# A ViT tower block with soft mixture-of-experts: first operands in one block, far logits of two tiles from PSUM, a new order of the opening, token sums in the last pair

## The chip, the cores and the metric

The kernel runs on one core of a Trainium2 chip. The metric is the device time of one execution in microseconds. The kernel before takes 305.63 us (median of 3 runs, 305.3 to 305.95).

A core has five engines, each with its own queue of instructions: PE (TensorE, matmuls; its weight loads are shown apart as PEld), DVE (VectorE), ACT (ScalarE), POOL (GpSimd) and SP (SyncE, which issues the DMAs here). SBUF is the working memory, PSUM the small memory that PE writes to. Engines wait for one another on semaphores, and each engine works through its queue in order.

## The reference, cut to what matters

```python
h = tok(x, W, b)                                  # patches (8 x 64 tokens) of 768 values -> 192
h = h + attn(layernorm(h))                        # one head of 192, softmax over the 64 tokens
h = h + ffn(layernorm(h))                         # soft mixture of 32 experts with 32 slots each

def ffn(x):                                       # b=8, l=64, d=192, E=32, S=32, H=768
    xn   = l2norm(x);  phin = scale * l2norm(phi)
    logits = einsum('bld,des->bles', xn, phin)
    d_w  = softmax(logits, axis=-1)               # over the 32 slots of one expert
    c_w  = softmax(logits.reshape(b, l, E*S))     # over all 1024 slots
    slots = einsum('bld,bles->besd', xn, d_w)
    h    = gelu(einsum('besd,edh->besh', slots, w1) + b1)
    eo   = einsum('besh,ehd->besd', h, w2) + b2
    return einsum('bkd,blk->bld', eo.reshape(b, E*S, d), c_w)
```

Everything is float32. Products that need it are made of split numbers: a high part that is rounded to PE's fast format, and the low rest.

## The kernel before

**Tiling.** The 512 tokens are four tiles of 128 rows (two images each). The experts run one after the other, in pairs, and two pairs are a group of four, so there are 8 groups (`NG`). The work falls into an opening (tokens, attention, logits, the first slots), the expert stage, and a short end.

**The opening.** Per tile: `tok` multiplies the patches by the token weights in six steps (`PK`), `stats1`, `pow1` and `norm1` are the first layernorm, `t1` transposes, `keys`, `scores`, `exps`, `pT`, `vv`, `values` and `attend` are the attention, `residual`, `pow2`, `norm2`, `t2`, `xnT` and `xnT_lo` the second norm with the split of its transpose. `logits` makes two PSUM banks of 512 logits for each tile. The first 128 logits (the "near" ones, of group 0) are reduced and exponentiated at once (`less_near_max`, `near_exp`, `sums`, `first_dwn`). The other 896 (the "far" ones) are copied from PSUM to `pe_exp` in SBUF by ACT (`far_copy`, two copies a tile, L498), reduced to a maximum for each expert by DVE (`far_max`, L683), lessened by it (`less_far_max`, L691; POOL does tile 2 in `less_far`) and exponentiated (`far_exps`, L502). `slots_first` multiplies the normed tokens by the near weights; its sums are split by `slots_hi_first` on ACT (L440) and `slots_lo_first` on DVE (L618), first the columns of expert 0 in all four banks (part 0), then the other three experts' (part 1). `w1_first` and `w2_first` on POOL make the low parts of the weights of experts 0 and 1, after `w1_split` and `w2_split` of ACT have made the high parts. `gelu_table` loads ACT's table for the Gelu (L509).

**The order of the opening.** Each engine has a table in its code: every stage with a number for each tile. `turns` sorts them by the number, and that is the order of the engine's queue. The numbers set nothing but the order.

**DMA.** SP issues the token weights with the bias (`wtokT` into `eog`, 672 KB), the patches of tiles 0 and 1, the attention weights, tile 2, phi, tile 3, the weights of experts 0 to 3 (two transfers each, 1155 KB) and b2. Before its data comes, PE runs `WARM_UP` matmuls of ones.

**The expert stage.** `f1_pair` makes the hidden rows of two experts: for the first all products with the 128 first rows of d (`full_rows(0)`, high weight by high x, high by low, low by high, column tile by column tile), then those with the 64 others (`half_rows`), then `full_rows(1)` of the second. `f2` multiplies by w2, in two halves of 128 rows (`r`), from the high and low parts of the gelu (`h_split` on DVE, L591 and L594). ACT copies the second half of each f2 bank to `eol` (L531), DVE adds (L790) into `eot`, and SP sends that to `eog`. `f2` of the pair's second expert uses a bank again that such an add has to have read, so it waits on `eo_add`. `combine` (L1087) sums the experts of one group into Y, `output_bias` (L1115) adds b2 by the weights' sums.

**The token sums.** `totals` on DVE (L758 to L765, eight instructions) makes the sums of the softmax over all slots. In the last group it stands in the first pair (u == 0), after the two `h_split`. PE transposes its result (`sum_transposes`, L1099) between the two halves of the second expert's f2 of that pair, and ACT copies it to `gateT`.

## Time and profile before

| what | value |
|---|---|
| time, median of 3 runs | 305.63 us (305.3 to 305.95) |
| time of the profiled execution | 305.52 us |
| its span | 303.7 us |
| PE / PEld busy | 97% / 92% |
| DVE, ACT, POOL busy | 82%, 73%, 25% |
| DMA | 48.5 MB, mean 160 GB/s |

The span is the stretch from the first to the last instruction that the profiler recorded; 1.8 us of the execution's time lie around it. PE is busy nearly throughout, so the share of an engine in the chain that ended last, and the few waits of PE, say more than the busy shares.

In the page's 40 slices (7.6 us each), PE shows 9 everywhere but in the first slice and the ones that hold the token sums and the end:

```
PE   7999999999999999999999999999999999998995
DVE  0568998989798979887988889897979797969751
ACT  1379689969686969586968696878688767877740
POOL 1274568035003500340033202230124003500000
```

### The profile page before, as it was taken

The numbers are of one execution on the slowest core, as the hardware profiler recorded it, in microseconds if no ns is written. First come the engines' busy times: TensorE is split into PE (matmuls) and PEld (weight loads), VectorE is DVE, ScalarE is ACT, GpSimd is POOL, SyncE is SP. The second block draws the span as 40 slices with busy tenths as digits, with TensorE's granted clock in tenths as the row PEclk, the third lists the DMA queues.
The fourth block names the chain that finished last, engine by engine and source line by source line (L and its number), as shares of the span: only waits on it lengthen the run. The fifth ranks groups of instructions, "written<-read, shape, count | busy, mean of one in ns | idle before, by whom it ended". The sixth has DMA issues, their size and how long they took to land.

```text
span 303.7 us, 7603 instructions
## 1 busy us (share of the span) xinstructions
PE 295.3 (97%) x2604; PEld 279.1 (92%) x2604; DVE 247.7 (82%) x437; ACT 221.3 (73%) x486; POOL 74.8 (25%) x111
## 2 busy tenths in 40 slices
PE   7999999999999999999999999999999999998995
PEld 7998678899999999999999999999999999998993
DVE  0568998989798979887988889897979797969751
ACT  1379689969686969586968696878688767877740
POOL 1274568035003500340033202230124003500000
PEclk9999999999999999999999999999999999999998
DMA  7992000828180847076616653474438352910112
GB/s 252 376 411 78 0 2 0 311 65 317 43 312 8 278 136 293 20 231 186 237 74 182 233 189 122 128 266 149 183 71 319 108 230 57 325 35 12 41 41 65
DMA packets 20430, 48.50 MB, mean 160 GB/s; under 512 B 2266, under 2 KB 11452, under 8 KB 20412
## 3 DMA queue, kind: packets, MB, share of 16 engines
q1 hardware_dynamic: 20412, 48.26, 46.4%
q8 instruction: 11, 0.18, 0.3%
q14 instruction: 7, 0.06, 0.1%
HBM read 41.56 MB, written 0.39 MB: 138 GB/s over the span
## 4 chain that ended last, share of the span: by engine, by line
PE 83%; DVE 7%; ACT 6%; DMA 2%; issue 1%; SPq 0%; DVEq 0%; ACTq 0%
PE R L1071 24%; PE R L1010 22%; PE R L1026 11%; PE R L1072 11%; PE R L969 5%; PE Y L1087 4%; PE R L860 3%; DMA pe_exp<-xT_dram 2%; ACT hf L418 1%; PE R L1107 1%; DVE mE L683 1%; DVE hl L594 1%; DVE pe_exp L691 1%; ACT w2s L405 1%; ACT pe_exp L502 1%
## 5 line engine op out<-in xcount | busy, mean ns | idle before, releaser
L1071 PE MATMUL R<-w2s,hh 128*128 128x384 f32 x384 | 112.8, 362 | 1.5 <-DVE eot L790 1.2
L418 ACT ACTIVATE hf<-R,raw 128x256 f32<-128x256 f32 x192 | 73.8, 495 | 31.6 <-PE R L1026 25.8
L1072 PE MATMUL R<-w2s,hl 128*128 128x192 f32 x384 | 96.1, 250 | 0.0
L1071 PEld LDWEIGHTS R<-w2s,hh 128*128 128x128 f32 x384 | 72.2, 188 | 3.1 <-DVE eot L790 1.7
L1072 PEld LDWEIGHTS R<-w2s,hl 128*128 128x128 f32 x384 | 73.4, 191 | 0.0
L594 DVE TENSOR_TENSOR hl<-hf,hh 128x512 fp32r<-128x512 f32 x96 | 64.3, 698 | 3.3
L1010 PE MATMUL R<-xABh,w1h 128*128 128x256 f32 x192 | 56.4, 294 | 0.0
L1010 PE MATMUL R<-xABl,w1h 128*128 128x256 f32 x192 | 54.2, 282 | 0.0
L1010 PE MATMUL R<-xABh,w1l 128*128 128x256 f32 x192 | 54.2, 282 | 0.0
L316 POOL TENSOR_TENSOR dwn<-pe_exp,rE 128x128 f32 (+1 forms) x32 | 20.0, 649 | 127.0 <-DVE rE L717 125.4
L591 DVE CAST hh<-hf 128x512 fp32r<-128x512 f32 x64 | 28.7, 449 | 22.8 <-ACT hf L418 22.6
L581 DVE TENSOR_TENSOR w2s<-raw,w2s 128x1152 fp32r<-128x1152 f32 x30 | 40.2, 1339 | 3.9 <-ACT w2s L405 3.8
L576 DVE TENSOR_TENSOR w1l<-raw,w1h 128x1152 fp32r<-128x1152 f32 x30 | 41.9, 1396 | 0.0
L316 POOL TENSOR_TENSOR cws<-pe_exp,tE 128x128 f32 (+1 forms) x32 | 30.1, 968 | 38.8 <-PE R L1107 38.8
L1010 PEld LDWEIGHTS R<-xABh,w1h 128*128 128x128 f32 x192 | 36.5, 190 | 3.0 <-issue 1.7
L400 ACT ACTIVATE w1h<-raw 128x1152 fp32r<-128x1152 f32 x32 | 39.1, 1223 | 0.0
L531 ACT ACTIVATE eol<-R 128x192 f32<-128x192 f32 x64 | 23.7, 370 | 20.8 <-PE R L1072 20.8
L405 ACT ACTIVATE w2s<-raw 128x1152 fp32r<-128x1152 f32 x32 | 38.2, 1193 | 0.0
L1010 PEld LDWEIGHTS R<-xABl,w1h 128*128 128x128 f32 x192 | 36.7, 191 | 0.0
L1010 PEld LDWEIGHTS R<-xABh,w1l 128*128 128x128 f32 x192 | 36.6, 191 | 0.0
L1026 PE MATMUL R<-xCh,w1h 64*128 64x256 f32 x192 | 28.9, 297 | 0.5 <-issue 0.5
L1026 PE MATMUL R<-xCl,w1h 64*128 64x256 f32 x192 | 27.2, 279 | 0.0
(187 smaller groups left out, 436.0 us busy)
## 6 DMA issues: line engine op xcount, KB each, us to landing
raw<-wts_dram SPq DMA_DIRECT2D x32, 579.0 KB, 5.3
raw<-wts_dram SPq DMA_DIRECT2D x32, 576.0 KB, 4.0
eog<-eot SPq DMA_DIRECT2D x56, 96.0 KB, 3.3
pe_exp<-xT_dram SPq DMA_DIRECT2D x4, 384.0 KB, 6.1
phi_in_rows<-phi_dram SPq DMA_DIRECT2D x1, 768.5 KB, 7.6
phi_in_rows<-eot SPq DMA_DIRECT2D x8, 96.0 KB, 2.8
eog<-wtokT_dram SPq DMA_DIRECT2D x1, 672.0 KB, 4.8
wat<-wattnA_dram SPq DMA_DIRECT2D x1, 193.0 KB
```

The source lines that it names most:

```text
L316: return nc.gpsimd.tensor_tensor(dst[:, t, :].rearrange("p (e s) -> p e s", s=S), pe_exp[:, t, bass.ds(j * GC, GC)].rearrange("p (e s) -> ...
L400: nc.scalar.activation(w1h[:, par, :], raw[:, slot, 0:W1], ACT.Copy).then_inc(w1_hi, 1)
L405: nc.scalar.activation(w2s[:, par, :, 0:D], raw[:, slot, W1:W1 + W2].rearrange("p (t d) -> p t d", t=HT), ACT.Copy).then_inc(w2_hi, 1)
L418: g = nc.scalar.activation(hf[:, at:at + ROWS], f1_bank_of(slot // 2, par, k)[:, m * ROWS:(m + 1) * ROWS], ACT.Gelu, bias=raw[:, slot, W1 ...
L576: nc.vector.tensor_tensor(w1l[:, par, :], raw[:, slot, 0:W1], w1h[:, par, :].bitcast(F32), ALU.subtract).then_inc(w1_lo, 1)
L581: nc.vector.tensor_tensor(w2s[:, par, :, D:2 * D], raw[:, slot, W1:W1 + W2].rearrange("p (t d) -> p t d", t=HT), w2s[:, par, :, 0:D].bitca ...
L591: nc.vector.tensor_copy(hh[:, par, 2 * k:2 * k + 2, :], hidden(par, k)).then_inc(h_hi, 1)
L594: nc.vector.tensor_tensor(hl[:, par, 2 * k:2 * k + 2, :], hidden(par, k), hh[:, par, 2 * k:2 * k + 2, :].bitcast(F32), ALU.subtract).then_ ...
L1010: y = mm(tile_of(second, t), w[:, second, c], x[:, slot, :], start=(not second and p == 0 and t % 2 == 0), stop=(second == 1 and p == 2), ...
L1026: y = mm(tile_of(second, t), w[rows, second, c], x[rows, slot, :], start=(second == 1 and p == 0 and t in BANK_FIRST), stop=(second == 0 a ...
L1071: mm(bank[:, 0:2 * D], hh[:, par, t, rows], w2s[:, par, t, :], start=(t == 0), stop=False)
L1072: x = mm(bank[:, 0:D], hl[:, par, t, rows], w2s[:, par, t, 0:D], start=False, stop=(t == HT - 1))
```

## The change

Six things are changed.

1. The token weights, the patches of tile 0 and the bias are one array (`firstT`), cut by pairs of the six steps and sent in three transfers of 320, 320 and 416 KB into the buffer of expert 3's weights. `tok(0)` waits for each piece as it comes to it. The weights of expert 3 are loaded after `tok` of all tiles.
2. `WARM_UP` goes from 11 matmuls to 6, `FILL` (matmuls of ones between the first slots and the first expert) from 5 to 3.
3. The far logits of tiles 0 and 1 are not copied: `far_max` and `less_far_max` read them in PSUM. Four of the eight copies of ACT go; what waited for them waits for `far_sub`.
4. All four tables have new numbers, and so a new order.
5. In the first pair the high products of expert 0 come first (`first_rows`, which starts at `sl_hi` and waits for `sl_lo` only for the last six), and its f2 (`f2_first`) takes the steps as the parts of the gelu are ready, in both halves.
6. `totals`, `sum_transposes` and the copy to `gateT` move from the first pair of the last group to the second (u == 1), with the transposes in bank 2. There f2 of the second expert uses banks 0 and 1 and does not wait for `eo_add`.

```diff
-WARM_UP = 11
+WARM_UP = 6
+K_STEPS = 2
-FILL = 5
+FILL = 3
+SUM_BANK = 2
+FAR_COPIED = 2
...
-        def f2_bank_of(u, second, r):
-            return R[:, ((0, 1), (2, 0))[second][r] if u == 0 else 3 + r, :]
+        def f2_bank_of(u, second, r, last=False):
+            if u == 0:
+                return R[:, ((0, 1), (2, 0))[second][r], :]
+            return R[:, r if last and second else 3 + r, :]
...
-            sp.dma_start(eog[:, 0:PK + 1, :], wtokT).then_inc(wtok_in, 16)
-            tokens_in(0)
-            tokens_in(1)
+            for n, done in enumerate(first_in):
+                c = slice(K_STEPS * n * (D + P), K_STEPS * (n + 1) * (D + P) + D * (n == len(first_in) - 1))
+                sp.dma_start(raw[:, EG - 1, c], firstT[:, c]).then_inc(done, 16)
+            tokens_in(1)
...
+            sp.wait_ge(tok_mm, NT)
+            sp.wait_ge(ve_up, NT)
+            load(EG - 1, EG - 1)
...
-            turns((pow1, (8.7, 10.8, 12.6, 16.2,)), (phi_pow, (14.3,)), (pow2, (25.2, 26.4, 30.5, 33.5,)),
+            turns((pow1, (8.1, 10.2, 15.3, 15.8,)), (phi_pow, (13.4,)), (pow2, (23.2, 26.6, 29.3, 33.2,)),
...
-                    if last and u == 0:
-                        act.wait_ge(gT_mm, 1)
-                        nc.scalar.activation(gateT[:, :], R[0:3 * E, 4, :], ACT.Copy).then_inc(gT_up, 1)
                     if more:
                         w2_split(a + 2, 0, nxt, grp)
                     low_copy(1, 0)
+                    if last and u == 1:
+                        act.wait_ge(gT_mm, 1)
+                        nc.scalar.activation(gateT[:, :], R[0:3 * E, SUM_BANK, :], ACT.Copy).then_inc(gT_up, 1)
                     low_copy(1, 1)
...
+            def far_logits(t):
+                if t < FAR_COPIED:
+                    return by_expert((Y, R)[t][:, 0:2, :].rearrange("p a n -> p (a n)"), EG, E)
+                return by_expert(pe_exp[:, t, :], EG, E)
+
             def far_max(t):
-                dve.wait_ge(far_cp, 2 * t + 2)
-                nc.vector.tensor_reduce(mE[:, t, EG:], by_expert(pe_exp[:, t, :], EG, E), AX.X, ALU.max).then_inc(far_mx, 1)
+                if t < FAR_COPIED:
+                    dve.wait_ge(lg_mm, 2 * t + 2)
+                else:
+                    dve.wait_ge(far_cp, 2 * (t - FAR_COPIED) + 2)
+                nc.vector.tensor_reduce(mE[:, t, EG:], far_logits(t), AX.X, ALU.max).then_inc(far_mx, 1)
...
-                    if u == 0 and last:
+                    if u == 1 and last:
                         totals()
...
+                def first_rows():
+                    for high in (True, False):
+                        if not high:
+                            pe.wait_ge(sl_lo, 2)
+                        for t in range(HT):
+                            c = slice(P * t, P * t + P)
+                            for w, x in ((w1h, xABh), (w1l, xABh)) if high else ((w1h, xABl),):
+                                mm(tile_of(0, t), w[:, 0, c], x[:, 0, :], start=(high and w is w1h and t % 2 == 0),
+                                   stop=False, skip_group_check=True)
...
-                    pe.wait_ge(sl_lo, 2 if first else j * 4 + 4 + MORE)
-                elif last_group:
-                    pe.wait_ge(gT_up, 1)
-                full_rows(0)
+                    pe.wait_ge(*((sl_hi, 2) if first else (sl_lo, j * 4 + 4 + MORE)))
+                first_rows() if first else full_rows(0)
...
-                if second and not (u == 0 and r == 0):
+                if second and not (r == 0 if u == 0 else last):
...
-                    f2(a + 1, u, 1, 0)
-                    if u == 0 and last:
+                    f2(a + 1, u, 1, 0, last)
+                    if u == 1 and last:
                         sum_transposes()
-                    f2(a + 1, u, 1, 1)
+                    f2(a + 1, u, 1, 1, last)
```

What the new order does to DVE's queue is shown at three places. The first is the opening where the attention of tile 0 comes back: `hh<-Y` is the low part of phi, the four instructions from `h<-R,arec,h` on are `residual` of a tile, `arec` is `prob_sums`, `xnp` is `norm2`. Before:

```order
L743 TENSOR_TENSOR hh<-Y,hh 128x512 x2
L652 SCALAR_TENSOR_TENSOR h<-R,arec,h 128x192
L654 BN_STATS st<-h 128x6
L655 BN_AGGR mv<-st 128x2
L656 TENSOR_SCALAR pw<-mv 128x1
L652 SCALAR_TENSOR_TENSOR h<-R,arec,h 128x192
L654 BN_STATS st<-h 128x6
L655 BN_AGGR mv<-st 128x2
L656 TENSOR_SCALAR pw<-mv 128x1
L645 RECIPROCAL arec<-asum 128x1
L661 TENSOR_SCALAR xnp<-h,mv,pwr 128x192 x2
```

The same place in the changed kernel, where `nmx<-R` is `score_max` of tile 2:

```order
L765 TENSOR_TENSOR hh<-Y,hh 128x512 x2
L666 SCALAR_TENSOR_TENSOR h<-R,arec,h 128x192
L668 BN_STATS st<-h 128x6
L669 BN_AGGR mv<-st 128x2
L670 TENSOR_SCALAR pw<-mv 128x1
L675 TENSOR_SCALAR xnp<-h,mv,pwr 128x192
L659 RECIPROCAL arec<-asum 128x1
L654 TENSOR_REDUCE nmx<-R 64x1 x2
L666 SCALAR_TENSOR_TENSOR h<-R,arec,h 128x192
```

`norm2` of tile 0 now stands directly behind the first `residual`, and `prob_sums(1)` and `score_max(2)`, which stood ahead of it, behind that.

The second place is the end of DVE's opening: `mE<-pe_exp` is `far_max`, `pe_exp<-...,mE 128x896` is `less_far_max`, `xABl` and `xCl` are `slots_lo_first`, of part 0 with 128 columns and of part 1 with 384. Before:

```order
L691 TENSOR_TENSOR pe_exp<-pe_exp,mE 128x896
L683 TENSOR_REDUCE mE<-pe_exp 128x28
L618 TENSOR_TENSOR xABl<-Y,xABh 128x128 x2
L618 TENSOR_TENSOR xCl<-R,xCh 128x128 x2
L683 TENSOR_REDUCE mE<-pe_exp 128x28
L691 TENSOR_TENSOR pe_exp<-pe_exp,mE 128x896
L698 TENSOR_REDUCE nM<-mE 128x4
L699 TENSOR_TENSOR tE<-mE,nM 128x128
L618 TENSOR_TENSOR xCl<-R,xCh 128x384 x2
L618 TENSOR_TENSOR xABl<-Y,xABh 128x384 x2
```

And in the changed kernel:

```order
L713 TENSOR_TENSOR pe_exp<-R,mE 128x896
L726 TENSOR_REDUCE sE<-pe_exp 128x4
L727 RECIPROCAL rE<-sE 128x4
L706 TENSOR_REDUCE mE<-pe_exp 128x28 x2
L632 TENSOR_TENSOR xABl<-Y,xABh 128x128 x2
L632 TENSOR_TENSOR xCl<-R,xCh 128x128 x2
L713 TENSOR_TENSOR pe_exp<-pe_exp,mE 128x896
L720 TENSOR_REDUCE nM<-mE 128x4
L721 TENSOR_TENSOR tE<-mE,nM 128x128
L632 TENSOR_TENSOR xCl<-R,xCh 128x384 x2
```

`far_max` of tile 3 now stands ahead of the first part of `slots_lo_first`, and `less_far_max` of tile 1 is read from PSUM (`R`).

The third place is the last group, first pair: `b2r` to `ru` is `totals`, `eot` the add that frees a bank for f2. Before:

```order
L594 TENSOR_TENSOR hl<-hf,hh 128x512 x2
L758 CAST b2r<-b2s 96x192
L759 TENSOR_TENSOR b2r<-b2s,b2r 32x192
L760 TENSOR_TENSOR uE<-sE,tE 128x128
L761 CAST uR<-uE 128x4x32
L762 TENSOR_TENSOR uR<-uE,uR 128x4x32
L763 CAST uR<-uE 128x4x32
L764 TENSOR_REDUCE uS<-uE 128x4
L765 RECIPROCAL ru<-uS 128x4
L576 TENSOR_TENSOR w1l<-raw,w1h 128x1152
L790 TENSOR_TENSOR eot<-R,eol 128x192
```

In the changed kernel the same eight stand at the end of the queue, in the last pair:

```order
L608 TENSOR_TENSOR hl<-hf,hh 128x512 x2
L780 CAST b2r<-b2s 96x192
L781 TENSOR_TENSOR b2r<-b2s,b2r 32x192
L782 TENSOR_TENSOR uE<-sE,tE 128x128
L783 CAST uR<-uE 128x4x32
L784 TENSOR_TENSOR uR<-uE,uR 128x4x32
L785 CAST uR<-uE 128x4x32
L786 TENSOR_REDUCE uS<-uE 128x4
L787 RECIPROCAL ru<-uS 128x4
L812 TENSOR_TENSOR eot<-R,eol 128x192 x4
L847 SCALAR_TENSOR_TENSOR xn<-Y,ru,h 128x192 x4
```

In the first pair `w1l` and `eot` now follow the `hl` row at once, and in the last pair the four adds stand behind the eight.

## Rows read from the trace of the kernel before

**Rows 1.** The page: busy us (share of the span) xinstructions.
```profile
PE 295.3 (97%) x2604; PEld 279.1 (92%) x2604; DVE 247.7 (82%) x437; ACT 221.3 (73%) x486; POOL 74.8 (25%) x111
```

**Rows 2.** Waits of PE, whole span: total us, times, longest us.
```profile
PE R L1071 <- DVE eot L790: 1.2, 1, 1.2
```

**Rows 3.** Timeline of SP and PE, opening: start us, us, instructions [idle before <-releaser].
```profile
1.20 0.90 SPq L239 DMA_DIRECT2D pe_exp<-xT_dram  x2
...
1.14 4.55 PE L835 MATMUL R<-ones 128*128 128x128 f32 x22 [1.14 <-POOL mhalf L289]
6.52 6.36 PE L860 MATMUL R<-eog,pe_exp 128*128 128x192 f32 x36 [0.83 <-DMA pe_exp<-xT_dram]
...
14.25 2.11 PE L860 MATMUL R<-eog,pe_exp 128*128 128x192 f32 x12
...
44.69 1.38 PE L956 MATMUL R<-ones 128*128 128x128 f32 x10
```

**Rows 4.** A stage of windows, PE alone: us, PE busy (x), granted clock, DMA share, GB/s.
```profile
4.00:5.00 1.00, 1.00 (x7) 1.00 0.98 333
```

**Rows 5.** The instructions of tile pe_exp up to 20 us: its DMAs' time to landing.
```profile
DMA to landing us min/median/max: 5.3/6.1/8.1
```

**Rows 6.** Timeline of DVE, first residual.
```profile
25.38 0.42 DVE L652 SCALAR_TENSOR_TENSOR h<-R,arec,h 128x192 f32<-128x192 f32 x1 [0.18 <-PE R L929]
```

**Rows 7.** Windows of DVE alone, 24.75 to 50 us, their sum.
```profile
sum 25.25, DVE 23.49; mean DVE 4.70
```

**Rows 8.** Timeline of POOL: the low part of expert 0's w1.
```profile
19.29 4.06 POOL L326 TENSOR_TENSOR w1l<-raw,w1h 128x192 fp32r<-128x192 f32 x6 [0.99 <-ACT w1h L400]
```

**Rows 9.** Timeline of DVE, end of the opening.
```profile
33.08 0.29 DVE L675 TENSOR_REDUCE mE<-Y 128x4 f32<-128x128 f32 x1
...
34.08 0.28 DVE L704 TENSOR_REDUCE sE<-pe_exp 128x4 f32<-128x128 f32 x1
...
44.92 0.49 DVE L618 TENSOR_TENSOR xABl<-Y,xABh 128x128 fp32r<-128x128 f32 x2 [0.19 <-ACT xABh L440]
...
45.80 1.09 DVE L683 TENSOR_REDUCE mE<-pe_exp 128x28 f32<-128x896 f32 x1
46.92 1.46 DVE L691 TENSOR_TENSOR pe_exp<-pe_exp,mE 128x896 f32<-128x896 f32 x1
```

**Rows 10.** Timeline of ACT, end of the opening.
```profile
45.25 0.51 ACT L498 ACTIVATE pe_exp<-R 128x384 f32<-128x384 f32 x1
45.70 0.93 ACT L440 ACTIVATE xCh<-R 128x384 fp32r<-128x384 f32 x2
...
48.41 0.96 ACT L502 ACTIVATE pe_exp<-pe_exp 128x896 f32<-128x896 f32 x1 [0.17 <-DVE pe_exp L691]
...
49.58 1.28 ACT L509 ACT_TABLE_LOAD   x1
```

**Rows 11.** Timeline of PE, first f2, where it waits for the gelu.
```profile
54.47 0.44 PE L1071 MATMUL R<-w2s,hh 128*128 128x384 f32 x1 [0.30 <-DVE hl L594]
```

**Rows 12.** Timeline of DVE, last group.
```profile
275.69 0.25 DVE L758 CAST b2r<-b2s 96x192 fp32r<-96x192 f32 x1
...
277.67 1.33 DVE L576 TENSOR_TENSOR w1l<-raw,w1h 128x1152 fp32r<-128x1152 f32 x1
278.92 0.35 DVE L790 TENSOR_TENSOR eot<-R,eol 128x192 f32<-128x192 f32 x1
...
291.24 0.35 DVE L790 TENSOR_TENSOR eot<-R,eol 128x192 f32<-128x192 f32 x1
```

**Rows 13.** Timeline of PE, last group.
```profile
277.51 0.60 PE L1099 MATMUL R<-ident,uR 128*96 128x128 f32 x4
279.32 0.44 PE L1071 MATMUL R<-w2s,hh 128*128 128x384 f32 x1 [1.22 <-DVE eot L790]
...
281.12 0.30 PE L1010 MATMUL R<-xABh,w1h 128*128 128x256 f32 x1
...
295.29 1.52 PE L1087 MATMUL Y<-eog,cwT 128*64 128x192 f32 x16
```

More of the change, by code:

```diff
@@ L530, in low_copy @@
                         wait(act, eo_add, e * 2 + (r - 1))
-                        nc.scalar.activation(eol[:, r, :], f2_bank_of(u, second, r)[:, D:2 * D],
+                        nc.scalar.activation(eol[:, r, :], f2_bank_of(u, second, r, last)[:, D:2 * D],
                                              ACT.Copy).then_inc(eo_cp, 1)
@@ L765, in totals @@
                 nc.vector.reciprocal(ru[:, :], uS[:, :]).then_inc(gate_up, 1)
[L767 to L773 removed]
+            turns((fold_qk, (13.3,)), (phi_sums, (13.2,)), (stats1, (6.8, 9.0, 12.1, 14.3,)),
+                  (norm1, (8.7, 10.8, 16.3, 16.6,)), (score_max, (18.1, 19.8, 24.2, 27.6,)),
+                  (prob_sums, (19.5, 24.1, 27.2, 29.1,)), (residual, (21.9, 24.6, 28.0, 31.9,)),
+                  (norm2, (23.8, 27.3, 30.2, 33.9,)), (xnT_lo, (26.9, 29.9, 33.1, 35.8,)),
+                  (less_near_max, (29.2, 33.4, 35.3, 37.9,)), (sums, (30.5, 36.1, 37.5, 39.4,)),
+                  (far_max, (30.9, 36.5, 39.8, 40.8,)), (token_max, (43.6,)), (phi_lo, (20.6, 25.7,)),
+                  (slots_lo_first, (41.8, 44.1,)), (less_far_max, (34.2, 38.4, 42.6,)), (phi_scale, (15.4, 16.9,)))
             dve.wait_ge(far_exp, NT)
@@ L1073, in f2, with f2_first, step @@
                 x.then_inc(f2_bank, 1)
+            def f2_first():
+                pe.wait_ge(w2_lo, 1)
+                def step(t, r, high, low):
+                    bank = f2_bank_of(0, 0, r)
+                    rows = slice(P * r, P * r + P)
+                    if high:
+                        x = mm(bank[:, 0:2 * D], hh[:, 0, t, rows], w2s[:, 0, t, :], start=(t == 0), stop=False)
+                    if low:
+                        x = mm(bank[:, 0:D], hl[:, 0, t, rows], w2s[:, 0, t, 0:D], start=False, stop=(t == HT - 1))
+                    return x
+                pe.wait_ge(h_lo, 1)
+                for r in range(2):
+                    pe.wait_ge(gelu_bank, r + 1)
+                    for t in (0, 1):
+                        step(t, r, True, True)
+                pe.wait_ge(h_hi1, 1)
+                for r in range(2):
+                    for t in (2, 3):
+                        step(t, r, True, False)
+                pe.wait_ge(h_lo, 2)
+                for r in range(2):
+                    for t in (2, 3):
+                        step(t, r, False, True)
+                pe.wait_ge(h_lo, 3)
+                for r in range(2):
+                    for t in (4, 5):
+                        x = step(t, r, True, True)
+                    x.then_inc(f2_bank, 1)
             def combine(j, last):
@@ L1152 @@
     wtok = t("L0_tok_W").T.reshape(PK, P, D).transpose(1, 0, 2)
-    bias = np.broadcast_to(t("L0_tok_b"), (P, 1, D))
+    first = np.concatenate([wtok, x[0]], axis=2).reshape(P, PK * (D + P))
+    bias = np.broadcast_to(t("L0_tok_b"), (P, D))
     phi = t("L0_ffn_phi").reshape(D, PT, P).transpose(2, 1, 0).reshape(P, PT * D)
@@ L1168 @@
     arrays = {
-        "xT": x,
-        "wtokT": np.concatenate([wtok, bias], axis=1),
+        "xT": x[1:],
+        "firstT": np.concatenate([first, bias], axis=1),
         "wattnA": attn[:P],
```

108 lines of the change are left out of this document (55 added, 53 removed).

## The prediction, made before the changed kernel ran

> **What bounds the kernel now.** I read the page first. PE is busy for 295.3 of 303.7 us of span and DVE for 82% [rows 1], so only what ends PE's idle time, or makes its queue longer or shorter, can move the end. The waits of PE over the whole span come next: the longest by far is one of 1.2 us in a matmul of f2 for the add `eot` of DVE [rows 2]; the reader is to see that it occurs once, in the last group [rows 13]. Then the timelines. The expert stage between them has no wait of PE, so the change can gain or lose in two places: before the first f2, and around the token sums. In the opening PE waits 0.83 us for the patches at 6.52 [rows 3] and then works on almost without a gap, though not on what is needed first. From the first residual at 25.38 [rows 6] DVE takes over: it is busy for 23.49 of the 25.25 us up to 50 us [rows 7]. At the end of the opening ACT is the last: its far exponentials end in the table load at 49.58, and the first gelu can start only behind it [rows 10]. PE, which has begun with the first expert, stands at 54.47 for the first expert's gelu parts [rows 11]. So the opening is worth what ACT's table load gains, and not what PE's first matmul gains.
>
> **The change, part by part.**
>
> *The first block.* The same 1056 KB (672 of weights and bias, 384 of patches) have to come before `tok(0)` can end. Before, PE began only with the last byte, at 6.52, and took 12 passes (two for each matmul) of 6.36/36 = 0.177 us, 2.1 us in all: end at 8.6 [rows 3]. Now eight of the twelve can run while the last piece comes. If it lands when the patches did (6.5), four passes are left, 0.7 us: end at 7.2, a gain of 1.4. A third issue of SP costs about 0.45 us (0.90 for two [rows 3]) and may take some of that; the bounds are 0 and 1.6. What is late next is the data: `tok(3)` ran at 14.25 [rows 3], its transfer was the slowest of the four, 8.1 us [rows 5], and it was issued near 5.4, so it landed at about 13.5. Its place among the bytes is the same. The gain at `tok(3)` is so at most 14.25 − 13.5 = 0.75.
>
> *The order of the opening.* Before the attention of tile 0 PE now does three things fewer: `scores(2)` (4 passes), `vv(1)` (4) and `pT(1)` (1). At 0.12 us for a pass of 128 columns (1.38 us for the 10 of the filler [rows 3]) and 0.17 for 192 that is 4 × 0.12 + 4 × 0.17 + 0.12 = 1.3 us. With the 0.75 the first residual starts some 2.0 us earlier, at 23.4 instead of 25.38 [rows 6]. DVE then has the same instructions to do plus the two groups moved behind it (`prob_sums(1)`, `score_max(2)`, an estimate of 0.65 us from a 0.28 us reduce [rows 9] and what they take in start and wait), and it now waits twice: `norm2(0)` stands directly behind `residual(0)` and needs POOL's power first (an estimate of 0.7, from the small instructions on both engines), and `norm2(1)` needs a power that stands behind `w1_first(0)` on POOL, 4.06 us long [rows 8], which costs 0 to 0.7. Against that stand the 25.25 − 23.49 = 1.76 us in which DVE idled [rows 7], most of which go since its inputs are earlier. I take these as even: DVE keeps its 2.0 us to the last subtraction of the opening.
>
> *Far logits from PSUM.* DVE's reduce of 128 logits takes 0.29 us from PSUM and 0.28 from SBUF [rows 9], so `far_max` costs the same; I cost it at nothing. ACT loses four copies of about 0.5 us each [rows 10], which it made while it waited for others anyway: nothing by itself. PSUM is held longer: `slots_first` now waits for the subtraction of tile 0, and the first expert for tile 1's. Both stand well ahead of `far_max(2)` in DVE's queue, and `slots_first` needs the near sums of tile 3 anyway, so nothing; if that cover is gone, the cost is one subtraction, 1.46 at most [rows 9].
>
> *End of the opening.* `far_max(3)`, 1.1 us [rows 9], now stands ahead of part 0 of `slots_lo_first`. ACT's part 1 copies (45.70) need that part. So ACT has 2.0 − 1.1 = 0.9 us of DVE's gain there. It also loses the 0.17 us it waited for `less_far_max(3)` [rows 10], which now stands directly behind, and has no copy of tile 3 (45.25) between any more. The table load gains 0.9 + 0.17 and a little: I take 1.2 us; bounds 0.3 (DVE's waits at `norm2` cost 0.9 more than the idle time that goes) and 2.0 (all of DVE's gain).
>
> *First pair.* `first_rows` starts at the high parts of the slots and no longer needs the low ones, and `FILL` is two matmuls, four passes, 0.5 us shorter. PE gets to its waits earlier by that, but the f2 waits for the gelu, whose chain gains 1.2. `f2_first` takes away the wait of 0.30 at 54.47 [rows 11]; DVE's add that f2 of the second expert needs is behind the same chain, so PE is held there again. Nothing above the 1.2. `w2_first(0)` now lies late on POOL, behind `less_far`: by ACT's gain it ends some 2 us before the first f2. If it did not, PE would stand.
>
> *Token sums.* In the first pair PE's queue goes from 277.51 to 279.32 without an f2 matmul: transposes and the wait for the add [rows 13]. `totals` held that add: it took DVE from 275.69 to 277.67, 1.98 us, and then the split and the start of the add took 278.92 − 277.67 = 1.25 [rows 12]. Without it the add starts at 275.69 + 1.25 = 276.94 and ends at 277.29, 0.2 us before PE asks for it. So all 1.81 us go. In the last pair the four transposes come back: 4 × 0.12 = 0.48 us. Is `totals` ready there? DVE ended its splits at 291.24 [rows 12]; with totals behind them, 293.2. PE is done with the first half of f2 there at 295.29 − 1.8 = 293.5 (one half takes 281.12 − 279.32 = 1.80 [rows 13]). It is ready, by 0.3 us. The adds that totals delays, to 293.2, feed transfers needed at the last combine, over 3 us later; the banks of f2 no longer wait for them. Net −1.81 + 0.48 = −1.33 us, bounds −1.8 (transposes hidden) and −0.9.
>
> *Sum.* −1.2 − 1.33 = −2.5 us, against the execution profiled (305.52 us, 1.8 more than its span): 303.0. Its time is 0.1 us from the median of the runs, so I leave that.
>
> **A rule against it: the warm-up.** The 22 passes of ones before the data took 4.55 us, about 0.2 each, while the 10 passes of the filler, the same shape, took 1.38, about 0.12 [rows 3]. PE ran the first ones at the lower of its two levels (1.2 GHz) and `tok(0)` at the higher (2.4 GHz), though the granted clock is printed as 1.00 there too [rows 4]. With 12 passes the warm-up ends near 1.14 + 12 × 0.2 = 3.6 us, and PE idles until the first piece. The Trainium skill says of this ("TensorE: Matmul & The Clock Gate", Part 1: The HAM clock gate) that the throttled state is the default and activity releases it. By that page the shorter warm-up may leave `tok(0)` slow. The sum above goes by the rows, at 0.177 a pass; what the slow level would make is the second rival.
>
> **Rivals.**
>
> *ACT and PE keep up with DVE.* If `far_max(3)` is not what ACT waits for, the whole 2.0 us arrive: 305.5 − 2.0 − 1.3 = 302.2. For it: `slots_hi_first` can start earlier; against: part 1 of it needs both low parts of the slots.
>
> *The start gains nothing.* Were `tok(0)` at the low level, its 12 passes would take 3.8 us, which eats the 1.4; or the wait for `w1_first(0)` on POOL holds `norm2(1)` for all of its 4.06 us. Then the opening gains 0 to 0.6 and the time is 305.5 − 0.3 − 1.3 = 303.9. For it: the gap between the warm-up and the first piece, and DVE at 93% with no slack for a new wait. Against: the table load has reserve from 0.75 at `tok(3)`, as PE waits for data there in any case.
>
> *Slower.* If the clock stays low through the first three tiles and the fold between, 40 passes cost 0.16 us more each, 6.4 us. Less the 1.4 of the start, the 1.3 of the order and the 1.33 of the end: 305.5 + 2.4 = 307.9. It decides once more than 25 passes are slow. Against it: PE is busy from the first piece on, as it was in the 4.55 us after which it ran fast.
>
> *The gain at the sums moves instead of going*: if the add is ready only after 277.51, or totals late in the last pair, part of 1.33 stays, up to 1.0: 304.0.
>
> **How the numbers follow.** Forecast 0.58 (303.0, its own range 302.4 to 303.6); all of DVE's gain 0.13 (302.2); start gains nothing 0.16 (303.9); sums' gain moves 0.07 (304.0); slower 0.06 (307.9). The range 302.1 to 304.2 leaves out the slower case and the ends of two others. A measurement of this kernel tells about 0.2% (0.6 us) from no change. Faster by more, below 305.0: all cases but the slower one and a little of the two at 304: 0.91. Same 0.04, slower 0.05.
>
> **What would show it.** `tok(0)` ends near 7.2 and the first residual is near 23.4; the table load is at 48.4; the wait of 1.2 for `eot` in the last group is gone, with the transposes ahead of the last half f2. It is wrong if the passes of `tok(0)` take over 0.25 us, if DVE idles over a microsecond before `xnp` in the opening, or if PE shows a wait for `gate_up` or `eot` in the last group.

## The result, and the profile after

The changed kernel takes 304.35 us (median of 8 runs, 304.04 to 304.64), the kernel before 305.44 us beside it (8 runs, 305.03 to 305.95). The ratio is 0.9966, 95% interval 0.9956 to 0.9975: faster by 0.3%, about 1.1 us. Every execution compared here was a fast one. The forecast was 303.0 us with a range of 302.1 to 304.2; the time lies 0.15 us above that range. The profiled execution took 304.27 us with a span of 302.5 us, 1.2 us less than before's 303.7.

The page of the changed kernel, its first part (columns as in [rows 1]):

```profile
PE 293.7 (97%) x2590; PEld 277.5 (92%) x2590; DVE 248.2 (82%) x437; ACT 219.8 (73%) x482; POOL 75.4 (25%) x111
```

Its waits of PE over the whole span (total us, times, longest us), which answer to [rows 2]:

```profile
PE R L883 <- DMA raw<-firstT_dram: 0.8, 1, 0.8
PE R L1118 <- issue: 0.8, 1, 0.8
PE R L1106 <- DVE eot L812: 0.7, 1, 0.7
PE R L1106 <- DVE hl L608: 0.3, 1, 0.3
```

The wait of 1.2 us for `eot` is gone. A new one of 0.7 stands under the same name, and it isn't in the last group: it is in the first pair, as the timeline of PE there shows:

```profile
52.47 0.41 PE L1118 MATMUL R<-w2s,hh 128*128 128x384 f32 x1 [0.75 <-issue]
...
59.46 0.44 PE L1106 MATMUL R<-w2s,hh 128*128 128x384 f32 x1 [0.72 <-DVE eot L812]
```

L1118 is `f2_first`, whose wait for the split `h_lo` the trace puts down to issue; L1106 is `f2` of the second expert, which waits at 57.33 for a part of the split (0.26) and at 59.46 for the first add. Before, PE waited 0.30 us at f2 of this pair [rows 11]; now it waits 1.73 in all, so it comes to its f2 earlier and stands there.

The opening, timelines of PE and DVE (start us, us, instructions, idle time before and what ended it), which answer to [rows 3, 6]; L640 adds the bias ahead of the statistics of a tile, and the row at 16.04 is that of tile 3:

```profile
1.14 2.93 PE L857 MATMUL R<-ones 128*128 128x128 f32 x12 [1.14 <-POOL mhalf L303]
3.86 1.64 PE L883 MATMUL R<-raw 128*128 128x192 f32 x8
6.32 0.92 PE L883 MATMUL R<-raw 128*128 128x192 f32 x4 [0.81 <-DMA raw<-firstT_dram]
...
7.35 0.36 DVE L640 TENSOR_TENSOR h<-R,raw 128x192 f32<-128x192 f32 x1 [5.95 <-PE R L883]
...
16.04 0.36 DVE L640 TENSOR_TENSOR h<-R,raw 128x192 f32<-128x192 f32 x1 [0.83 <-PE R L883]
...
23.53 0.42 DVE L666 SCALAR_TENSOR_TENSOR h<-R,arec,h 128x192 f32<-128x192 f32 x1
...
25.41 0.64 DVE L675 TENSOR_SCALAR xnp<-h,mv,pwr 128x192 f32<-128x192 f32 x1 [0.67 <-POOL pwr L324]
```

Tile 3 in the kernel before:

```profile
16.40 0.36 DVE L626 TENSOR_TENSOR h<-R,eog 128x192 f32<-128x192 f32 x1 [0.61 <-PE R L860]
```

Eight of the twelve passes run while the last piece is under way, the first residual comes at 23.53, and `norm2(0)` waits 0.67 us for POOL's power. The end of the opening on ACT, which answers to [rows 10]:

```profile
44.92 0.92 ACT L454 ACTIVATE xCh<-R 128x384 fp32r<-128x384 f32 x2 [0.80 <-DVE xCl L632]
...
46.49 1.78 ACT L516 ACTIVATE pe_exp<-pe_exp 128x896 f32<-128x896 f32 x2
...
48.49 1.28 ACT L523 ACT_TABLE_LOAD   x1
```

The table load has gained 1.09 us (49.58 to 48.49). Up to here all is close to the forecast. Then the first pair, POOL and DVE:

```profile
45.41 8.02 POOL L348 TENSOR_TENSOR w2s<-raw,w2s 128x192 fp32r<-128x192 f32 x12
53.39 3.00 POOL L330 TENSOR_TENSOR cws<-pe_exp,tE 128x128 f32<-128x128 f32 x4
...
50.73 0.71 DVE L605 CAST hh<-hf 128x512 fp32r<-128x512 f32 x1 [1.86 <-ACT hf L432]
51.48 0.90 DVE L608 TENSOR_TENSOR hl<-hf,hh 128x512 fp32r<-128x512 f32 x1
52.29 0.75 DVE L605 CAST hh<-hf 128x512 fp32r<-128x512 f32 x1
52.96 1.82 DVE L608 TENSOR_TENSOR hl<-hf,hh 128x512 fp32r<-128x512 f32 x2
...
57.80 1.34 DVE L590 TENSOR_TENSOR w1l<-raw,w1h 128x1152 fp32r<-128x1152 f32 x1
59.07 0.34 DVE L812 TENSOR_TENSOR eot<-R,eol 128x192 f32<-128x192 f32 x1
```

And the same in the kernel before:

```profile
46.90 3.84 POOL L334 TENSOR_TENSOR w2s<-raw,w2s 128x192 fp32r<-128x192 f32 x6
50.70 1.47 POOL L316 TENSOR_TENSOR cws<-pe_exp,tE 128x128 f32<-128x128 f32 x4
...
51.81 0.64 DVE L591 CAST hh<-hf 128x512 fp32r<-128x512 f32 x1 [1.04 <-ACT hf L418]
...
57.64 1.35 DVE L576 TENSOR_TENSOR w1l<-raw,w1h 128x1152 fp32r<-128x1152 f32 x1
58.91 0.35 DVE L790 TENSOR_TENSOR eot<-R,eol 128x192 f32<-128x192 f32 x1
```

DVE begins the splits of the hidden rows at 50.73, 1.08 us earlier than before (51.81), and ends them at 57.80, 0.16 us later than before (57.64). They take 7.07 us instead of 5.83. For the first 5.66 of these POOL is at work beside them: on the last pieces of `w2_first(1)` until 53.4 and on the combine weights `cws` until 56.39. Before, POOL was done at 52.17, 0.36 us behind the start of the first cast. The first add is at 59.07; before, it was at 58.91. The whole gain of the opening is gone within these ten instructions.

The token sums in the last group, DVE and PE, which answer to [rows 12, 13]:

```profile
277.17 0.35 DVE L812 TENSOR_TENSOR eot<-R,eol 128x192 f32<-128x192 f32 x1
...
291.55 0.61 DVE L812 TENSOR_TENSOR eot<-R,eol 128x192 f32<-128x192 f32 x2
...
291.80 0.60 PE L1166 MATMUL R<-ident,uR 128*96 128x128 f32 x4
292.15 0.42 PE L1106 MATMUL R<-w2s,hh 128*128 128x384 f32 x1
...
294.01 1.52 PE L1154 MATMUL Y<-eog,cwT 128*64 128x192 f32 x16
```

PE waits for nothing there. From f2 of the first pair (59.46 against 59.32 before) to the combine (294.01 against 295.29 [rows 13]) it gained 1.42 us.

### The profile page after: what moved, and what is told of

Same layout as the page of the kernel before. It is cut to its first block, busy times and chain, and to the rows that moved or that the text cites. A ratio compares the mean times of both kernels' runs of the same rounds, so it can differ in the third digit from the quotient of the medians.

```text
span 302.5 us, 7574 instructions
## 1 busy us (share of the span) xinstructions
PE 293.7 (97%) x2590; PEld 277.5 (92%) x2590; DVE 248.2 (82%) x437; ACT 219.8 (73%) x482; POOL 75.4 (25%) x111
## 4 chain that ended last, share of the span: by engine, by line
PE 81%; DVE 10%; DMA 4%; ACT 2%; SPq 2%; issue 1%; POOL 0%; DVEq 0%; ACTq 0%
PE R L1106 24%; PE R L1035 22%; PE R L1062 12%; PE R L1107 11%; PE R L993 5%; PE Y L1154 3%; DMA pe_exp<-xT_dram 3%; DVE hl L608 1%; DVE mE L706 1%; PE R L1174 1%; DMA phi_in_rows<-eot 1%; DVE hh L605 1%; PE R L883 1%; DVE pe_exp L713 1%; DVE h L666 1%
## 5 line engine op out<-in xcount | busy, mean ns | idle before, releaser
L1106 PE MATMUL R<-w2s,hh 128*128 128x384 f32 x372 | 109.5, 362 | 1.0 <-DVE eot L812 0.7
L1107 PE MATMUL R<-w2s,hl 128*128 128x192 f32 x372 | 93.1, 250 | 0.0
L1106 PEld LDWEIGHTS R<-w2s,hh 128*128 128x128 f32 x372 | 69.9, 188 | 2.6 <-DVE eot L812 1.0
L1107 PEld LDWEIGHTS R<-w2s,hl 128*128 128x128 f32 x372 | 71.1, 191 | 0.0
L1035 PE MATMUL R<-xABh,w1h 128*128 128x256 f32 x186 | 54.6, 293 | 0.0
L1035 PE MATMUL R<-xABl,w1h 128*128 128x256 f32 x186 | 52.5, 282 | 0.0
L1035 PE MATMUL R<-xABh,w1l 128*128 128x256 f32 x186 | 52.5, 282 | 0.0
L605 DVE CAST hh<-hf 128x512 fp32r<-128x512 f32 x64 | 29.5, 461 | 23.6 <-ACT hf L432 23.4
L330 POOL TENSOR_TENSOR cws<-pe_exp,tE 128x128 f32 (+1 forms) x32 | 31.7, 1019 | 38.7 <-PE R L1174 38.7
L1035 PEld LDWEIGHTS R<-xABh,w1h 128*128 128x128 f32 x186 | 35.3, 190 | 3.0 <-issue 1.7
L1035 PEld LDWEIGHTS R<-xABl,w1h 128*128 128x128 f32 x186 | 35.5, 191 | 0.0
```

Of the source, the lines that this page charges most:

```text
L330: return nc.gpsimd.tensor_tensor(dst[:, t, :].rearrange("p (e s) -> p e s", s=S), pe_exp[:, t, bass.ds(j * GC, GC)].rearrange("p (e s) -> ...
L605: nc.vector.tensor_copy(hh[:, par, 2 * k:2 * k + 2, :], hidden(par, k)).then_inc(h_hi, 1)
L1035: y = mm(tile_of(second, t), w[:, second, c], x[:, slot, :], start=(not second and p == 0 and t % 2 == 0), stop=(second == 1 and p == 2), ...
L1106: mm(bank[:, 0:2 * D], hh[:, par, t, rows], w2s[:, par, t, :], start=(t == 0), stop=False)
L1107: x = mm(bank[:, 0:D], hl[:, par, t, rows], w2s[:, par, t, 0:D], start=False, stop=(t == HT - 1))
```

## The experiments

The kernel before took 305.43 us (17 runs) beside the first four experiments, 305.39 (17) beside the next four and 305.78 (29) beside the last four, and each ratio is to the runs beside it. The profiled executions differ in when their data came, by up to a microsecond, so I compare stretches within one execution: R is the start of the first residual, T of the table load, S of the first split of hidden rows, A of the first add `eot`. "Splits" is from S to the instruction of DVE behind the last one.

| kernel | time us | ratio (interval) | R | T | T − R | splits | A |
|---|---|---|---|---|---|---|---|
| before | 305.44 | 1 | 25.38 | 49.58 | 24.20 | 5.83 | 58.91 |
| changed | 304.35 | 0.9966 (0.9956–0.9975) | 23.53 | 48.49 | 24.96 | 7.07 | 59.07 |
| e1 sums only | 303.92 | 0.9945 (0.9929–0.9962) | 25.08 | 49.29 | 24.21 | 5.82 | 58.62 |
| e2 no sums | 306.33 | 1.0022 (1.0012–1.0033) | 23.98 | 48.97 | 24.99 | 7.04 | 59.51 |
| e3 w2 early | 303.22 | 0.9923 (0.9910–0.9937) | 23.55 | 48.54 | 24.99 | 5.85 | 57.88 |
| e4 before, w2 late | 306.66 | 1.0038 (1.0023–1.0052) | 24.76 | 48.80 | 24.04 | 7.23 | 59.54 |
| e5 cws held | 304.16 | 0.9951 (0.9937–0.9965) | 24.24 | 49.22 | 24.98 | 6.34 | 59.07 |
| e6 sum ahead | 303.07 | 0.9924 (0.9906–0.9943) | 23.75 | 48.72 | 24.97 | 5.89 | 56.84 |
| e7 late start | 303.70 | 0.9942 (0.9929–0.9955) | 23.62 | 48.60 | 24.98 | 5.84 | 57.94 |
| e8 all copied | 305.63 | 1.0010 (0.9999–1.0021) | 23.93 | 50.84 | 26.91 | 5.83 | 60.18 |
| e9 copied early | 304.50 | 0.9961 (0.9951–0.9972) | 24.49 | 50.35 | 25.86 | 5.83 | 59.69 |
| e10 PSUM alone | 305.57 | 0.9990 (0.9979–1.0001) | 25.82 | 49.84 | 24.02 | 5.83 | 59.17 |
| e11 block alone | 305.81 | 0.9999 (0.9987–1.0010) | 25.74 | 49.94 | 24.20 | 5.83 | 59.27 |
| e12 lo ahead | 302.24 | 0.9893 (0.9876–0.9911) | 23.41 | 47.97 | 24.56 | 5.89 | 56.10 |

My theory after the result (A): POOL's work beside DVE's splits stretches them and eats the opening's gain. Its rivals were that the opening's order never paid, and that the first pair was held by its weights or by PE.

### The two halves of the change (e1, e2)

e1 is the kernel before with `totals`, the transposes and the copy of `gateT` moved to the last pair; e2 is the changed kernel with these three put back.

```
- if u == 0 and last:        # e2: + and - the other way round
+ if u == 1 and last:
      totals()
```

> The kernel before with only the token sums moved to the last pair (item 6 of the change). Theory A, that all of the measured gain of 1.1 us is the token sums and the opening gave nothing: 1.2 to 1.4 us faster than before (ratio 0.9955 to 0.996), with the wait of PE for eot in the last group gone and the opening as before. Rival B, that the sums gave only a part and the opening the rest: 0.5 to 0.8 us faster.

> The changed kernel with the token sums back in the first pair of the last group; all else as changed. Theory A: the same as before within 0.3 us (ratio 0.999 to 1.001), since the opening brings its table load 1.1 us forward and gives all of it back by the first add of eot. Rival B: 0.3 to 0.6 us faster than before.

The sums alone give 1.5 us, more than the whole change; the forecast of 1.33 lies within the interval (0.0038 to 0.0071 of the time, 1.2 to 2.2 us). The opening without them costs 0.9 us (0.4 to 1.0 by the interval), where one theory had nothing and the other a gain: neither expectation was met. Its table load is 0.61 us earlier than before's and its first add 0.60 later: it has lost on the way from T to A, 10.54 us against 9.33 before. The two halves make up the whole: 0.9945 × 1.0022 = 0.9967, measured 0.9966.

### POOL beside the splits (e3, e4, e5)

e3 is the changed kernel with `w2_first(0)` early in POOL's order, where POOL has nothing to do; e4 is the kernel before with it late; e5 leaves `w2_first` late and holds `cws`.

```
- (w2_first, (43.4, 46.4,))      # e3, on the changed kernel
+ (w2_first, (18.0, 46.4,))
- (w2_first, (26.9, 45.2,))      # e4, on the kernel before
+ (w2_first, (45.1, 45.2,))
+ if first:                      # e5, on the changed kernel, POOL ahead of cws
+     pool.wait_ge(h_lo, 6)
```

> The changed kernel with one number changed: w2_first(0) on POOL stands ahead of the first pow2 (18.0 instead of 43.4), so POOL works on w2 of one expert, not of two, behind less_far. Theory A, that POOL's w2_first(1) beside DVE's first h_split slows both (DVE 0.90 and 1.82 us for what takes 0.69 and 1.29): h_split at its old durations, the first add of eot 1.0 to 1.4 us earlier than in the changed kernel, time 303.1 to 303.5, 2.0 to 2.3 us faster than before. Rival C, that the slower DVE there comes from the transfer of the next weights (issued 52.17) or from PE's reads, and not from POOL: durations and time as in the changed kernel, 304.35 within 0.3. Rival D: POOL's earlier w2_first delays pow2(0) or slows DVE at 19 to 23 us, which costs 0.3 to 0.8 of what is won.

> The kernel before with w2_first(0) late (45.1 instead of 26.9), as in the changed kernel; nothing else. Theory A: POOL's work lies beside h_split here too, all its eight instructions of the first pair become longer, and the kernel is 0.8 to 1.4 us slower than before (POOL starts less_far 1.5 us later here, so w2_lo of expert 0 may also hold the first f2, at most 0.5 more). Rival C: no slower than by 0.3.

> The changed kernel, in which GpSimd's first combine weights (`cws` of group 0) wait until all six splits of the first pair are done; `w2_first(1)` still lies beside the first of them. Theory A (a share for each GpSimd operation that lies beside a split): in the changed kernel the splits from 53.4 on cost 0.2 + 0.08 + 0.2 us more than in the version with `w2_first` early, and these go: first sum of expert outputs near 58.6 instead of 59.07, time near 303.9 us against 304.35. Theory A2 (only `w2_first(1)` matters, or the splits wait for something else): first sum stays near 59.0, time 304.3. If the held weights are missed later, a wait of TensorE on `cws` shows and the time is above 304.3.

One number in POOL's table gives 1.1 us in one kernel and takes 1.2 us in the other; e3's interval lies wholly below the changed kernel's, e4's wholly above 1. POOL in e3:

```profile
45.44 3.85 POOL L348 TENSOR_TENSOR w2s<-raw,w2s 128x192 fp32r<-128x192 f32 x6
49.25 1.48 POOL L330 TENSOR_TENSOR cws<-pe_exp,tE 128x128 f32<-128x128 f32 x4
```

It ends at 50.73, 0.04 us before DVE's first split at 50.77. The groups of DVE and POOL (busy us, mean ns of one) say what each loses. The changed kernel, 50 to 58 us for DVE and 45 to 57 for POOL:

```profile
L608 DVE TENSOR_TENSOR hl<-hf,hh 128x512 fp32r<-128x512 f32 x6 | 4.8, 820 | 0.1
L605 DVE CAST hh<-hf 128x512 fp32r<-128x512 f32 x4 | 2.7, 674 | 1.9 <-ACT hf L432 1.9
...
L330 POOL TENSOR_TENSOR cws<-pe_exp,tE 128x128 f32<-128x128 f32 x4 | 3.0, 778 | 0.0
```

The same in e3:

```profile
L608 DVE TENSOR_TENSOR hl<-hf,hh 128x512 fp32r<-128x512 f32 x6 | 4.0, 690 | 0.2
L605 DVE CAST hh<-hf 128x512 fp32r<-128x512 f32 x4 | 1.7, 425 | 2.2 <-ACT hf L432 2.2
...
L330 POOL TENSOR_TENSOR cws<-pe_exp,tE 128x128 f32<-128x128 f32 x4 | 1.5, 408 | 0.0
```

A subtraction goes from 690 to 820 ns, a cast from 425 to 674, and POOL's own weights from 408 to 778. With `cws` held (e5) the later splits are back at their old length:

```profile
55.20 0.42 DVE L607 CAST hh<-hf 128x512 fp32r<-128x512 f32 x1
55.65 0.69 DVE L610 TENSOR_TENSOR hl<-hf,hh 128x512 fp32r<-128x512 f32 x1
```

The stretch is then 6.34 us: of the 1.22 us between the changed kernel and e3, `cws` has 0.73 and `w2_first(1)` 0.49. The time of e5 fell by 0.2 to 304.16, within its interval no difference from the changed kernel; its profiled execution had its first residual 0.7 us later (R 24.24), and the first add stayed at 59.07 for that reason; from R to A it is 0.71 us shorter. So theory A is shown by e3 and e4 in time, and its share for `cws` by the trace alone. The rival that the transfer of the next weights or PE's reads made DVE slow there is out: neither was touched in e3, and its splits are back at 5.85 us. Nor did `w2_first` come too late in the changed kernel: POOL was done with expert 1's at 53.43, and PE began that expert's f2 at 57.33.

### The wait for the first add (e6)

e6 is e3 with the first add ahead of the next weights' split in DVE's queue.

```
  if first and u == 0:
+     add_low(0, 0)
      dve.wait_ge(w1_lo, 2)
...
- add_low(0, 0)
+ if not (first and u == 0):
+     add_low(0, 0)
```

> The version with `w2_first` early (303.22 us), with VectorE's first sum of expert outputs, add_low(0, 0) of the first pair, ahead of the next weights' split instead of behind it. ScalarE has its copy ready at 56.64 and VectorE ends the splits at 56.62, so the sum would lie at 56.65 to 57.0 instead of 57.88, ahead of the time 57.5 at which TensorE asks. Theory D (TensorE's order from there on is the bound): the wait of 0.72 us goes and the time falls by as much, to near 302.5 us. Rival E (VectorE or ScalarE is the bound behind it, since the next splits are only moved): the wait shows up again at the next pair and the time stays at 303.2.

The wait of 0.72 is gone and did not come back: among PE's waits none for `eot` is left. The timeline of DVE, where the add now follows the last split at once:

```profile
56.84 0.36 DVE L812 TENSOR_TENSOR eot<-R,eol 128x192 f32<-128x192 f32 x1
```

The span fell from 301.2 to 300.7 us though this execution's opening was 0.18 later. The times do not tell it: 303.07 against 303.22, and the intervals of the ratios lie over each other. The trace speaks for theory D; in time it isn't told from rival E.

### The start (e7, e11)

e7 is e3 with `WARM_UP = 15`. e11 is the kernel before with the first block, the new order of loads and the short warm-up, and nothing else of the change.

> The version with `w2_first` early (303.22 us), with WARM_UP = 15 in place of 6: 18 more passes of warm-up at about 0.16 us hold TensorE until near 7.0 us, so that tok(0) ends near 9.2 us instead of 7.2 to 8.0; nothing else moves. Theory F (the start has slack: in this version's profiled execution the first statistics lay 0.77 us later than in the changed kernel's and the first residual came at the same 23.5 us): first residual near 23.6 to 24.0, time 303.2 to 303.5. Rival G (the opening hangs on tok(0), as the prediction's first step took in part): first residual 0.8 to 1.6 us later, time 304.0 to 304.8.

> The kernel before with nothing but the first block: first weight, bias and tile 0 in three transfers, the other loads in the changed kernel's order, WARM_UP = 6; its order tables, copies, sums and first pair are as before. Theory F (the start has slack): tok(0) ends 1 to 1.6 us earlier than before and the first residual stays at 25.0 to 25.4, time 305.2 to 305.6 us. Rival G (the start is on the path): first residual near 23.9, time near 304.2 us.

In e7 the first statistics of DVE lay at 8.74 us, 1.4 later than in the changed kernel and 0.6 later than in e3 (8.12), and the first residual at 23.62, 0.09 and 0.07 later. T (48.60) and A (57.94) are within 0.06 us of those of e3. The time, 303.70, lies between the two expectations, 0.5 us above e3's, with intervals that meet. In e11 `tok(0)` came earlier (first statistics at 8.06, before at 8.85) and nothing else did: 305.81 against 305.78, ratio 0.9999. The first block by itself is worth nothing that these runs can tell (the interval leaves room for 0.4 us either way).

What the first residual hangs on is tile 3. From its statistics to the first residual the five profiled executions with the old order (before, e1, e4, e10, e11) took 8.98 or 8.99 us, and the nine with the new order 7.48 to 7.50, while the statistics themselves lay anywhere from 15.77 to 17.01, in eight of the fourteen behind a wait of PE for tile 3's patches. So the order ahead of the attention of tile 0 is worth 1.49 us, and the earlier first residual of the changed kernel is its doing; the other 0.36 of the 1.85 us is the statistics of tile 3 at 16.04 instead of 16.40, less than they differ between two executions of one order. That it is PE's shorter queue which makes the 1.49 is worked out from its three stages and not tried one by one.

### The far logits (e8, e9, e10)

e8 and e9 are e3 with `FAR_COPIED = 0`: all eight copies of ACT are back, and the waits that stood on `far_sub` stand on `far_cp`. They differ in where the four stand. e10 is the kernel before with this part of the change alone.

```
- (far_copy, (36.5, 37.2, 39.2, 39.8,))                             # e3
+ (far_copy, (30.2, 30.4, 34.2, 34.4, 36.5, 37.2, 39.2, 39.8,))     # e8
+ (far_copy, (30.15, 30.2, 34.0, 34.2, 36.5, 37.2, 39.2, 39.8,))    # e9
```

> The version with `w2_first` early (303.22 us), with the far logits of tiles 0 and 1 copied to SBUF by ScalarE again (four copies, 2.1 us of ScalarE between 32 and 36 us) and read from there by VectorE. Theory H (the copies are hidden, the prediction costed their going at nothing): less than 0.2 us, 303.2 to 303.4. Rival I (they set part of the gain: ScalarE's copies hold up the transposes' copies, and VectorE's subtraction from SBUF beside GpSimd costs 1.27 instead of 1.08 us): table load 0.3 to 1.0 us later than 48.5, time 303.5 to 304.2 us.

> The version with `w2_first` early (303.22 us) and all far logits copied, as in the run before (305.63 us, table load at 50.84), but with ScalarE's copies of tile 0 both ahead of `w1_split(1)` and those of tile 1 ahead of near_exp(1)'s place where they can be, so that VectorE's idle 1.50 us before far_max(0) goes. Theory I (the far logits from PSUM carry a large part of the opening's gain, whatever the copies' places): VectorE's wait falls to near 0.4 us, table load near 49.8, time 304.3 to 304.8, still over 1 us above 303.22. Rival K (the loss was only my placing of the copies): table load near 48.6, time 303.2 to 303.6.

> The kernel before with nothing but the far logits of tiles 0 and 1 read from PSUM (four copies of ScalarE less, 2.1 us; VectorE's maximum and subtraction read the banks); its own order tables stay. If the piece pays by itself (theory I), the table load comes 0.5 to 1.2 us ahead of 49.58 and the time is 304.3 to 305.0 us against 305.4. If it pays only with a new order, as the prediction's cost of nothing says, VectorE's order holds the load at 49.3 to 49.6 and the time is 305.2 to 305.6.

In the order of before the part gives 0.18 us from R to T and in time 0.2, which is not told from nothing. In the new order its going costs 0.87 us (e9) to 1.92 us (e8) from R to T, and in time 0.9 us (e9: 1.28 faster than the kernel before beside it, where e3 was 2.21) to 2.5 (e8: 0.24 slower, more than either expectation had). e9 and e8 have the same four copies, so 1.05 of e8's 1.92 us are the copies' places and not the copies. Where that lies is seen in DVE's first two far steps. e9:

```profile
34.88 1.09 DVE L706 TENSOR_REDUCE mE<-pe_exp 128x28 f32<-128x896 f32 x1 [0.44 <-ACT pe_exp L512]
38.15 1.42 DVE L713 TENSOR_TENSOR pe_exp<-pe_exp,mE 128x896 f32<-128x896 f32 x1
```

and in the changed kernel, with POOL beside it:

```profile
33.40 1.06 DVE L706 TENSOR_REDUCE mE<-Y 128x28 f32<-128x896 f32 x1
36.64 1.08 DVE L713 TENSOR_TENSOR pe_exp<-Y,mE 128x896 f32<-128x896 f32 x1
...
36.53 2.99 POOL L340 TENSOR_TENSOR w1l<-raw,w1h 128x192 fp32r<-128x192 f32 x6
```

A wait of 0.44 us that the new order has no room for, and 0.34 us for a subtraction that reads SBUF beside POOL, are 0.78 of the 0.87; in e8 the wait is 1.50 us. That these two are the whole is worked out from the rows and not tried. POOL gains too: the six pieces of `w1_first(1)` take 2.99 us here and 3.84 in e8, beside the subtraction that reads SBUF:

```profile
38.54 3.84 POOL L340 TENSOR_TENSOR w1l<-raw,w1h 128x192 fp32r<-128x192 f32 x6
38.65 1.41 DVE L713 TENSOR_TENSOR pe_exp<-pe_exp,mE 128x896 f32<-128x896 f32 x1
```

### ACT's wait for the first low parts (e12)

In the changed kernel ACT stands 0.80 us for `xCl` at 44.92, since `far_max(3)` is ahead of it on DVE. e12 is e6 (the kernel with the early `w2_first(0)` and the early add) with that put back behind `slots_lo_first(0)`.

```
- (far_max, (30.9, 36.5, 39.8, 40.8,))
+ (far_max, (30.9, 36.5, 39.8, 42.0,))
```

> The version with the first sum ahead (303.07 us), in which VectorE takes far_max(3) behind slots_lo(0) again, as the kernel before had it. ScalarE's wait of 0.80 us for `xCl` before its second half of the slots' images shrinks to about 0.1; VectorE idles some 0.5 us for ScalarE's first half and its later work comes 0.5 us later. Theory L (ScalarE is the bound up to the table load): table load near 48.3 instead of 48.72, time near 302.7. Rival M (VectorE's later split of the slots, which TensorE awaits, is the bound): TensorE's wait at the second half of f1 grows by 0.5 us, first sum of expert outputs no earlier than 56.8, time 303.1 to 303.6.

Timelines of ACT and PE in e12:

```profile
44.30 0.91 ACT L454 ACTIVATE xCh<-R 128x384 fp32r<-128x384 f32 x2 [0.30 <-DVE xCl L632]
47.97 1.28 ACT L523 ACT_TABLE_LOAD   x1
...
48.34 0.39 PE L1064 MATMUL R<-xCh,w1h 64*128 64x256 f32 x2 [0.66 <-issue]
```

ACT's wait is 0.30, T − R falls from 24.97 to 24.56 us, and PE's new wait of 0.66 costs nothing that shows: from T to A it is 8.13 us, and 8.12 in e6. Theory L holds by the trace; in time e12 is 0.8 us below e6, but the two intervals meet, and 0.3 us of the profiled difference is an earlier first residual. e12 takes 302.24 us, ratio 0.9893 (0.9876 to 0.9911): 3.5 us faster than the kernel before, and its interval lies below the changed kernel's. It is the fastest kernel of this study.

## Why the prediction was wrong

By its own steps:

- **The first block.** `tok(0)` was to end at 7.2; the first statistics are at 7.35, 1.5 us earlier than before. The step's mechanism was right, and so was its warning that tile 3's data is late next. Of the 0.75 us it took for `tok(3)`, 0.36 show at the statistics of tile 3, within what executions differ; e11 and e7 show no gain from the block and no loss from a late start.
- **The order of the opening.** First residual 23.4 forecast, 23.53 measured; `norm2(0)` waits 0.67 for a forecast of 0.7; `norm2(1)` doesn't wait for POOL. Of the 2.0 us 1.85 came: 1.49 by the order, forecast at 1.3, and 0.36 by the time of tile 3. DVE kept them to the last subtraction (44.94 instead of 46.92), as the step said.
- **Far logits from PSUM,** costed at nothing. In before's order that is what it is (e10). As part of this change it is worth 0.87 us or more (e9). The step looked at what the reduce costs and at ACT, and not at the copy as a thing that DVE waits for once it is early, nor at POOL beside the subtraction. The sum wasn't hurt, because the opening's stretch was estimated for the whole.
- **End of the opening.** Table load forecast at 48.4, at 48.49 in the trace: 1.09 us for 1.2. The mechanism is the one that the step named, `far_max(3)` ahead of the low parts: put back, it gives 0.41 us (e12), where the step had set 1.1 for it. T − R is then still 24.56 us for 24.20 before; what holds these 0.36 stays open.
- **First pair: this step failed.** It said "Nothing above the 1.2" and asked of POOL's late `w2_first(0)` only whether it ends in time. It does. But it pushes `w2_first(1)` and `cws` behind it, from 50.73 on beside DVE's splits, and these grew by 1.24 us (5.83 to 7.07). The term was missing from the sum and has the size of the opening's whole gain. The trace of before had a price for that: the last subtraction of the opening took 1.46 us beside POOL's `w2_first(1)` [rows 9]. The one of tile 1, which DVE began at 42.67 ahead of POOL's instruction, took 1.06, and then it was POOL that was late, with 1.16 us for a `dwn` that takes 0.40 alone:

```profile
42.67 1.06 DVE L691 TENSOR_TENSOR pe_exp<-pe_exp,mE 128x896 f32<-128x896 f32 x1
42.84 1.16 POOL L316 TENSOR_TENSOR dwn<-pe_exp,rE 128x128 f32<-128x128 f32 x1
```

  The step's other claim, that `f2_first` takes away the wait of 0.30, has no gain in it: PE comes earlier and waits 1.73 us at f2 of the pair for DVE's chain. `first_rows` and `f2_first` were not run by themselves, so what they are worth stays open.

- **Token sums.** −1.33 forecast; −1.42 from the profile and −1.5 in e1. The transposes cost 0.35 us instead of 0.48.

With the failed term put in, the sum is −1.09 + 1.24 − 1.42 = −1.27 us, and the profiled execution took 1.25 less than before's. Without it, the kernel that only moves `w2_first(0)` away (e3) takes 303.22 us, where the prediction had 303.0. The rivals at 303.9 and 304.0 come nearest in time, but neither took place: the opening gained its microsecond and lost it ten microseconds later, and no part of the sums' gain moved. The slow level of the clock, the condition of the rivals at 303.9 and 307.9, hardly showed in the changed kernel's profile: eight passes of `tok(0)` took 1.64 us and four 0.92, so one more pass costs (1.64 − 0.92)/4 = 0.18 us, as before. It did show in others of the same opening. In e12 the twelve passes took 3.67 us, the first eight 0.32 us apart, which is the rival's 3.8 us and the lower level (1.2 GHz), though the granted clock is printed as 1.00; PE had done six warm-up matmuls up to 3.87, and came to the fast passes near 6.5. It cost nothing at R (23.41, the earliest of all), since R hangs on tile 3. So the condition of the rival came about there, and its price was not paid.

The Trainium skill ("SBUF — State Buffer", section "Who interferes with whom") has the rule that the step should have asked about: a VectorE instruction with two SBUF inputs contends with a GpSimd instruction that reads SBUF, and one with at most one SBUF input, outside the 2-port modes, doesn't. The trace agrees on both halves: 690 to 820 ns for `hl<-hf,hh`, with two inputs in SBUF, and 1.08 us beside POOL for `pe_exp<-Y,mE`, whose large input is in PSUM. The casts, which have one input in SBUF, went from 425 to 674 ns, so they fall under the rule only if they ran in such a 2-port mode, which no run here shows. The section also says that the order of issue decides who blocks. That agrees too: a DVE subtraction among the splits lost 0.13 us on average and 0.21 at most, beside pieces of POOL that take 0.4 to 0.5 us alone, about the rest of one; and a `w2_first` piece that began beside the last subtraction of the opening (1.46 us) took 1.45 us in the changed kernel, for 0.52 to 0.53 alone.
